# Value tiles stored unsplit and unpadded, and split or spread per batch where they are read

**Profiler page.** How to read it: one execution, slowest core, us unless ns; L and a number is a source line. 1 busy time by engine, 2 the same in 40 slices (tenths; PEclk the granted TensorE clock), 3 DMA queues, 4 the chain that set the end, 5 groups by cost and what they waited for, 6 DMA issues and landing times.

```text
span 883.3 us, 19868 instructions
## 1 busy us (share of the span) xinstructions
PE 794.7 (90%) x7215; PEld 655.9 (74%) x7232; DVE 658.4 (75%) x1506; ACT 429.6 (49%) x889; POOL 465.7 (53%) x584
## 2 busy tenths in 40 slices
PE   6986689999999989878789999999999988999986
PEld 4565567777777766556557888888887778999975
DVE  2543567677778798884889989998888776866774
ACT  4421136555656555754656555555544543444432
POOL 3003256776677656762436566566555674555430
PEclk9997799999999999987869999999999998999988
DMA  8293998678767766344432222222213000122232
GB/s 266 87 379 124 173 162 138 103 155 133 122 109 127 129 96 104 81 114 103 100 66 59 55 59 57 59 56 56 59 44 83 11 3 8 39 71 76 81 114 90
DMA packets 86815, 87.14 MB, mean 99 GB/s; under 512 B 23543, under 2 KB 81017, under 8 KB 86461
## 3 DMA queue, kind: packets, MB, share of 16 engines
q1 hardware_dynamic: 82954, 79.59, 41.6%
q10 hardware_dynamic: 3764, 6.29, 1.9%
HBM read 30.82 MB, written 16.75 MB: 54 GB/s over the span
## 4 chain that ended last, share of the span: by engine, by line
PE 64%; DVE 16%; issue 5%; ACT 4%; POOL 1%; SPq 1%; DMA 1%; DVEq 0%; ACTq 0%
PE a_misc L85 15%; PE a_pair L85 11%; PE a_s L904 8%; PE a_s L671 4%; PE a_pair L695 3%; PE a_pair L865 3%; PE a_pair L850 3%; PE a_pair L713 3%; PE a_s L669 3%; PE a_pair L1003 3%; PE a_s L85 2%; PE a_s L827 2%; DVE a_rest L1314 2%; ACT a_parts L1041 2%; DVE c_z L1403 1%
## 5 line engine op out<-in xcount | busy, mean ns | idle before, releaser
L1299 DVE TENSOR_REDUCE a_nm<-a_s 128x2 f32<-128x512 f32 (+1 forms) x192 | 127.6, 680 | 60.5 <-PE a_s L671 58.7
L1808 POOL TENSOR_TENSOR c_hidden<-c_hid,c_hidden 128x256 fp32r<-128x256 f32 x128 | 95.8, 748 | 138.8 <-DVE c_hid L1541 138.6
L1070 ACT ACTIVATE a_pT<-a_pair 128x512 f32<-128x512 f32 x192 | 113.7, 597 | 94.1 <-PE a_pair L695 87.6
L1167 ACT ACTIVATE a_pT<-a_pair 77x512 f32<-77x512 f32 x128 | 75.9, 593 | 146.9 <-PE a_pair L850 142.3
L904 PE MATMUL a_s<-c_w,c_hidden 128*128 128x256 f32 x768 | 118.0, 293 | 0.0
L85 PE MATMUL a_pair<-c_fxh,c_w 128*128 128x256 f32 x512 | 100.9, 289 | 10.5 <-DVE c_hid L1541 10.3
L1713 POOL TENSOR_SCALAR_AFFINE_SELECT a_pT<-a_pT 128x256 f32<-128x256 f32 (+1 forms) x192 | 91.0, 493 | 18.7 <-ACT a_pT L1070 18.7
L904 PEld LDWEIGHTS a_s<-c_w,c_hidden 128*128 128x128 f32 x768 | 99.3, 191 | 0.7 <-issue 0.4
L85 PEld LDWEIGHTS a_pair<-c_fxh,c_w 128*128 128x128 f32 x512 | 79.5, 192 | 13.0 <-DVE c_hid L1541 12.9
L1541 DVE TENSOR_SCALAR c_hid<-a_pair,ff_b_col 128x256 f32<-128x256 f32 x128 | 61.3, 480 | 30.4 <-ACT c_hidden L1193 30.2
L671 PE MATMUL a_s<-a_sk,a_sq 96*128 96x256 bf16 (+1 forms) x512 | 74.7, 248 | 7.9 <-DMA a_sk<-a_parts 3.5
(11 more groups left out here) (241 smaller groups left out, 2145.9 us busy)
## 6 DMA issues: line engine op xcount, KB each, us to landing
a_sq<-a_parts SPq DMA_DIRECT2D x96, 128.0 KB, 4.4
a_sk<-a_parts SPq DMA_DIRECT2D x96, 128.0 KB, 4.6
a_sq<-c_parts SPq DMA_DIRECT2D x96, 128.0 KB
g_vv<-vv_rows SPq DMA_DIRECT2D x16, 308.0 KB
vv_rows<-x_vv SPq DMA_DIRECT2D x9, 512.0 KB, 3.3
x<-in_xT SPq DMA_DIRECT2D x16, 256.0 KB, 5.9
res<-in_x SPq DMA_DIRECT2D x16, 256.0 KB, 5.7
out<-g_fin SPq DMA_DIRECT2D x16, 256.0 KB, 2.1
```

The source lines that it names most:

```text
L1070: nc.scalar.activation(pT[g % NPT][:], stps[g % 2][:], ACT.Exp).then_inc(s_exp, 1)
L1167: nc.scalar.activation(pT[g % NPX][0:SC], st_ps[0:SC, :], ACT.Exp).then_inc(c_exp, 1)
L1299: nc.vector.tensor_reduce(nm[c % 2][:, QT * heads[0] + qt:QT * heads[-1] + qt + 1:QT], sps[g % 2][:].rearrange("p (h k) -> p h k", h=len(h ...
L1808: nc.gpsimd.tensor_tensor(hl(m), hid[n % NHID][:], f32(hh(m)), ALU.subtract).then_inc(c_hl, 1)
```

**Starting point.**

| | before |
|---|---|
| time, median of three runs | 887.15 us |
| profiled execution: time, span | 885.0 us, 883.3 us |
| TensorE busy | 794.7 us (90%) |
| VectorE busy | 658.4 us (75%) |
| ScalarE busy | 429.6 us (49%) |
| GpSimd busy | 465.7 us (53%) |
| DMA packets, bytes | 86815, 87.14 MB |
| packets under 512 B | 23543 |

**Computes.**

```python
def multihead(q_in, k_in, v_in, wq, wk, wv, wo, causal):
    q, k, v = q_in @ wq.T, k_in @ wk.T, v_in @ wv.T      # then split in 16 heads of 16
    scores = jnp.einsum('bqhd,bkhd->bhqk', q, k)          # minus 1e10 above the diagonal if causal
    att = jax.nn.softmax(scores / 16, axis=-1)
    return jnp.einsum('bhqk,bkhd->bqhd', att, v).reshape(B, Sq, D) @ wo.T

h = layernorm(x + multihead(x, x, x, ..., causal=True), ln1_g, ln1_b)
h = layernorm(h + multihead(h, ctx, ctx, ..., causal=False), ln2_g, ln2_b)
h = layernorm(h + relu(h @ ff_w1.T + ff_b1) @ ff_w2.T + ff_b2, ln3_g, ln3_b)

qp, kp, vp = h @ Wq + bq, ctx @ Wk + bk, ctx @ Wv + bv
w = softmax(qp @ kp.T / 16)
xo = w @ vp
gate = concatenate((qp, xo)) @ Wg + bg
out = xo * mask * sigmoid(gate) + h
```

**Patch.** The gated values are copied once from PSUM (ScalarE) and stored as plain float32, 512 columns; the low part on VectorE is gone from the first stage. The cross values are stored as 256 columns without the ones. Both have rings of four tiles with four shared semaphores. In the cross loop the values of a batch are loaded into a 16-of-every-32-columns view of the tile, whose ones columns are those that the causal part wrote. In the gated loop each batch's values are loaded raw into the place of a causal probability tile (free once the last cross values are used), ScalarE makes the high part and GpSimd the low part, in slot 1 of each gated iteration.

```diff
@@ context_products
-    vs = [at(f"vs{i}", [P, H, 2 * DH], F32, place) for i, place in enumerate(("raw_ca_wq", "raw_ca_wo"))]
-    vv = [at(f"vv{i}", [P, 2, 2 * D], F32R, place) for i, place in enumerate(("ca_wq0", "ca_wo0"))]
+    vs = [at(f"vs{i}", [P, D], F32, ("raw_ca_wq", "raw_ca_wo")[i // 2], 4 * D * (i % 2)) for i in range(NRING)]
+    vv = [at(f"vv{i}", [P, 2 * D], F32, place) for i, place in enumerate(("ca_wq0", "ca_wq1", "ca_wo0", "ca_wo1"))]
...
-                sp.wait_ge(s_vvl, i + 1)
-                sp.dma_start(d.vv[i * P:i * P + r], f32(vv[i % 2][0:r].rearrange("p x c -> p (x c)"))).then_inc(vv_stored[i % 2], 16)
+                sp.wait_ge(s_vvc, i + 1)
+                sp.dma_start(d.vv[i * P:i * P + r], vv[i % NRING][0:r]).then_inc(t.value_stored[i % NRING], 16)
                 sp.wait_ge(s_vsc, i + 1)
-                sp.dma_start(d.vc[i * P:i * P + r], vs[i % 2][0:r].rearrange("p h c -> p (h c)")).then_inc(vs_stored[i % 2], 16)
+                sp.dma_start(d.vc[i * P:i * P + r], vs[i % NRING][0:r]).then_inc(t.value_stored[i % NRING], 16)
...
-                atleast(pe, s_vvl, i - 1)
+                atleast(pe, s_vvc, i - 1)
...
-                atleast(act, vv_stored[i % 2], 16 * (i // 2))
-                nc.scalar.activation(vv[i % 2][0:r, 0, :], tps[i % 2][0:r, :], ACT.Copy).then_inc(s_vvh, 1)
+                atleast(act, t.value_stored[i % NRING], 16 * 2 * (i // NRING))
+                nc.scalar.activation(vv[i % NRING][0:r], tps[i % 2][0:r, :], ACT.Copy).then_inc(s_vvc, 1)
...
-                dve.wait_ge(s_vvh, i + 1)
-                nc.vector.tensor_tensor(vv[i % 2][0:r, 1, :], tps[i % 2][0:r, :], f32(vv[i % 2][0:r, 0, :]), ALU.subtract).then_inc(s_vvl, 1)
                 dve.wait_ge(s_vs, i + 1)
-                atleast(dve, vs_stored[i % 2], 16 * (i // 2))
-                nc.vector.tensor_copy(vs[i % 2][0:r, :, 0:DH], vps[0:r, 0:D].rearrange("p (h d) -> p h d", d=DH)).then_inc(s_vsc, 1)
+                atleast(dve, t.value_stored[i % NRING], 16 * 2 * (i // NRING))
+                nc.vector.tensor_copy(vs[i % NRING][0:r], vps[0:r, 0:D]).then_inc(s_vsc, 1)
@@ causal_cross_feed_gated
+    raw_vv = [gat(f"raw_vv{i}", [SC, 2 * D], F32, f"a_pT{i}") for i in range(ND)]
...
-                sp.dma_start(vc[c % NSTK].rearrange("p h c -> p (h c)"), d.vc[c * SC:(c + 1) * SC]).then_inc(c_stacked[c % NSTK], 16)
+                sp.dma_start(vc[c % NSTK][:, :, 0:DH], d.vc[c * SC:(c + 1) * SC].rearrange("s (h d) -> s h d", d=DH)).then_inc(c_stacked[c % NSTK], 16)
...
+                if c == 0:
+                    sp.wait_ge(c_av, 4 * B)
                 if c >= ND:
-                    sp.wait_ge(g_xo, c - ND + 1)
-                sp.dma_start(f32(gvv[c % ND][0:SC].rearrange("p x c -> p (x c)")), d.vv[c * SC:(c + 1) * SC]).then_inc(g_value[c % ND], 16)
+                    sp.wait_ge(g_vl, c - ND + 1)
+                sp.dma_start(raw_vv[c % ND][:], d.vv[c * SC:(c + 1) * SC]).then_inc(g_value[c % ND], 16)
...
                 pe.wait_ge(g_ptl, c + 1)
-                pe.wait_ge(g_value[c % ND], 16 * (c // ND + 1))
+                pe.wait_ge(g_vl, c + 1)
...
+            def value_high(c):
+                if not real(c):
+                    return
+                act.wait_ge(g_value[c % ND], 16 * (c // ND + 1))
+                if c >= ND:
+                    act.wait_ge(g_xo, c - ND + 1)
+                nc.scalar.activation(gvv[c % ND][0:SC, 0, :], raw_vv[c % ND][:], ACT.Copy).then_inc(g_vh, 1)
...
+                if k == 1:
+                    value_high(e - 1)
...
+            def value_low(c):
+                if not real(c):
+                    return
+                pool.wait_ge(g_vh, c + 1)
+                nc.gpsimd.tensor_tensor(gvv[c % ND][0:SC, 1, :], raw_vv[c % ND][:], f32(gvv[c % ND][0:SC, 0, :]), ALU.subtract).then_inc(g_vl, 1)
...
+                if k == 1:
+                    value_low(e - 1)
...
-        d.vc = nc.dram_tensor("vc_rows", (CT, H * 2 * DH), F32).ap()
+        d.vc = nc.dram_tensor("vc_rows", (CT, D), F32).ap()
...
-        d.vv = nc.dram_tensor("vv_rows", (CT, 4 * D), F32).ap()
+        d.vv = nc.dram_tensor("vv_rows", (CT, 2 * D), F32).ap()
```

More of the change, by code:

```diff
@@ L111, in context_products @@
     fold = sb("fold", [P, B, 2, KT, SCE], F32R)
-    at = lambda n, s, ty, place: nc.alloc_sbuf_tensor_at("x_" + n, s, ty, offset=t.place[place])
-    vs = [at(f"vs{i}", [P, H, 2 * DH], F32, place) for i, place in enumerate(("raw_ca_wq", "raw_ca_wo"))]
-    vv = [at(f"vv{i}", [P, 2, 2 * D], F32R, place) for i, place in enumerate(("ca_wq0", "ca_wo0"))]
+    NRING = len(t.value_stored)
+    at = lambda n, s, ty, place, off=0: nc.alloc_sbuf_tensor_at("x_" + n, s, ty, offset=t.place[place] + off)
+    vs = [at(f"vs{i}", [P, D], F32, ("raw_ca_wq", "raw_ca_wo")[i // 2], 4 * D * (i % 2)) for i in range(NRING)]
+    vv = [at(f"vv{i}", [P, 2 * D], F32, place) for i, place in enumerate(("ca_wq0", "ca_wq1", "ca_wo0", "ca_wo1"))]
     const_zeroed, const_made = sem("const_zeroed"), sem("const_made")
@@ L125, in context_products @@
     small, c_loaded = sem("x_small"), [sem("x_ctx") for _ in range(NC)]
[L126 to L129, removed]
+    names = ("pads", "ch", "cl", "wh", "wl", "k", "kp1", "kr", "kp2", "kp3", "wkq", "wkqh", "wkql", "a", "ah", "al", "w2", "w2h", "w2l", "wqg",
+             "wqgh", "wqgl", "vec", "colv", "rowa", "rowb", "rowh", "rowl", "cb", "cbf", "cbh", "cbl", "vv", "vvc", "vs", "vsc")
+    (s_pads, s_ch, s_cl, s_wh, s_wl, s_k, s_kp1, s_kr, s_kp2, s_kp3, s_wkq, s_wkqh, s_wkql, s_a, s_ah, s_al, s_w2, s_w2h, s_w2l, s_wqg,
+     s_wqgh, s_wqgl, s_vec, s_colv, s_rowa, s_rowb, s_rowh, s_rowl, s_cb, s_cbf, s_cbh, s_cbl, s_vv, s_vvc, s_vs,
      s_vsc) = (sem("x_" + n) for n in names)
     k_stored, a_stored, g_stored, row_stored, cb_stored = (sem("x_stored_" + n) for n in ("k", "a", "g", "row", "cb"))
-    vv_stored, vs_stored = t.vv_stored, t.vs_stored
     split = [("cwk", cwk[0][:], cwk[1][:], 1.0), ("cwv", cwv[0][:], cwv[1][:], 1.0), ("wv", wvv[0][:, :, 0:D], wvv[1][:, :, 0:D], 1.0),
@@ L347, in _ @@
             nc.vector.tensor_tensor(wqg[:, 1, :, :], two(fps[0]), f32(wqg[:, 0, :, :]), ALU.subtract).then_inc(s_wqgl, 1)
-            dve.wait_ge(s_ones, 2)
             for i in range(NTOK):
                 r = rows_of(i)
-                dve.wait_ge(s_vvh, i + 1)
-                nc.vector.tensor_tensor(vv[i % 2][0:r, 1, :], tps[i % 2][0:r, :], f32(vv[i % 2][0:r, 0, :]), ALU.subtract).then_inc(s_vvl, 1)
                 dve.wait_ge(s_vs, i + 1)
-                atleast(dve, vs_stored[i % 2], 16 * (i // 2))
-                nc.vector.tensor_copy(vs[i % 2][0:r, :, 0:DH], vps[0:r, 0:D].rearrange("p (h d) -> p h d", d=DH)).then_inc(s_vsc, 1)
+                atleast(dve, t.value_stored[i % NRING], 16 * 2 * (i // NRING))
+                nc.vector.tensor_copy(vs[i % NRING][0:r], vps[0:r, 0:D]).then_inc(s_vsc, 1)
                 if 3 + i < len(split):
@@ L360, in _ @@
         def _(pool):
-            for v in vs:
-                nc.gpsimd.memset(v[:, :, DH:2 * DH], 1.0).then_inc(s_ones, 1)
             nc.gpsimd.memset(f32(fold[:, :, :, :, SC:SCE]), 0.0).then_inc(s_pads, 1)
@@ L498, in causal_cross_feed_gated @@
     names = ("nmr", "half", "onef", "one", "pad", "z", "zg", "h", "ht", "xh", "xl", "sc", "max", "exp", "rec", "p", "pt", "pth", "ptl",
-             "gates", "xo", "fact", "gated", "fin")
+             "gates", "xo", "fact", "gated", "fin", "vh", "vl")
     (g_nmr, g_half, g_onef, g_one, g_pad, g_z, g_zg, g_h, g_ht, g_xh, g_xl, g_sc, g_max, g_exp, g_rec, g_p, g_pt, g_pth, g_ptl,
-     g_gates, g_xo, g_fact, g_gated, g_fin) = (sem("g_" + n) for n in names)
+     g_gates, g_xo, g_fact, g_gated, g_fin, g_vh, g_vl) = (sem("g_" + n) for n in names)
     real = lambda b: 0 <= b < B
@@ L611, in _ @@
                     if n == 4:
-                        for v in (*t.vv_stored, *t.vs_stored):
-                            sp.wait_ge(v, 16 * (t.value_tiles // 2))
+                        for i, v in enumerate(t.value_stored):
+                            sp.wait_ge(v, 16 * 2 * len(range(i, -(-CT // P), len(t.value_stored))))
                         for w, src in t.next_weights:
@@ L1928, in program @@
                 t.x = [sb(f"x{i}", [P, KT, S], F32, ctx) for i in range(2)]
-                t.vv_stored = [whole.enter_context(nc.semaphore(f"vv_stored_{i}")) for i in range(2)]
-                t.vs_stored = [whole.enter_context(nc.semaphore(f"v_stored_{i}")) for i in range(2)]
-                t.value_tiles = -(-CT // P)
+                t.value_stored = [whole.enter_context(nc.semaphore(f"value_stored_{i}")) for i in range(4)]
                 t.x_loaded = [whole.enter_context(nc.semaphore(f"x_first_{i}")) for i in range(2)]
```

**Predicted.** The prediction took the context stage's value loop to be bound by its stores. From 887.15 us it took 7 us off there and added 1 us for later costs, giving 881.0 us, range 877.0 to 887.0.

**Outcome.** Change in run time: -0.31%.

The changed kernel takes 884.77 us (median of 20 runs, 882.6 to 888.04) against 887.91 us for the kernel before (20 runs beside it, 884.71 to 893.79). The ratio is 0.9969, 95% interval 0.9956 to 0.9983: about 3 us faster, where 6 were forecast. The time lies inside the range given; the size of the gain was missed.

A forecast was written before the change was run, and what follows sets the result against it.

The forecast's parts named there:

- Context stage: Value loop of ten tiles, bound by stores: should run at TensorE's pace, last store near 64.6 instead of 71.65 us, 7 us earlier.
- The shift passed the barrier one to one: Causal stage, which starts behind a barrier after the context value loop: expected to move earlier one to one with it.
- Cross stage: Values scattered by head on loading delay the queue; queries load over an iteration ahead, so 0 to 2 us charged over the stage.
- the 5 us that the estimate feared: Cross stage queue: 77 x 16 pieces of 64 bytes estimated to add some 5 us per batch ahead of the queries.
- The prediction's rate per small piece: Cross stage: each 64-byte piece assumed to cost the queue about what a key piece does; six key loads took 4.22 us.
- Gated stage: ScalarE's added 0.6 us per batch nearly free, GpSimd's about 1.3 us can push a feed-forward low part back: 0.5 to 1 us charged.

**Why the prediction had the direction right and the size wrong.**

**Context stage, forecast 7 us earlier: right.** The value loop was bound by stores that held two buffers. The prediction had the last store of the loop at 64.6 us; it came at 63.09 us against 71.65 us before, of which 1.1 us lay ahead of the loop in that execution. The causal stage started 8.9 us earlier. With only the cross values stored unpadded in four buffers and scattered on loading, ScalarE still waited 6.33 us for a gated store and the time did not move (885.16 against 885.18 us), so the gain comes from the gated values stored once in four buffers. The shift passed the barrier one to one, as forecast.

**Cross stage, charged 0 to 2 us for scattered value loads: nothing was due.** The 16 x 1232 pieces raised the packets under 512 B from 23543 to 43255, and a load's issue from 0.54 to 0.86 us, not by the 5 us that the estimate feared. The loads of cross values kept their distance of 21.0 us from batch to batch with that part alone. The prediction's rate per small piece, taken from the key loads, was the wrong scale: six key loads held the queue 4.25 us, 0.7 us each, and one load of 1232 pieces 0.86 us, which suggests that the queue's time goes with the number of loads far more than with their pieces. The Trainium skill, "DMA: Bandwidth & Descriptors", section "Specifications", asks for transfers of at least 512 B for line rate. The engines were busy about a quarter of the time in this stage (0.27 of 500 to 520 us with that part alone, 0.26 before), so a lower rate ended no wait here, if there was one: no run measured the rate of these loads.

**Gated stage, charged 0.5 to 1 us for the split of the values: the failed step.** The prediction took ScalarE's 0.6 us as free, and saw in GpSimd's 1.3 us only its length. Measured by the lead (how much earlier the same instruction starts than in the kernel before), 10.5 us had been won at 715 us and 0.9 us was left at the end. With both parts of the split cut to two columns from batch 3 on, the kernel took 878.42 us, a ratio to the kernel before of 0.9924 (0.9895 to 0.9953) against 0.9969 (0.9956 to 0.9983) for the whole change: about 4 us is the split. With the identical work, but ScalarE's high part made one batch earlier, the ratios were 0.9928 (0.9902 to 0.9953) and, with the first batch kept in place, 0.9933 (0.9911 to 0.9954): over 3 us came back with no work removed. The sum carried 1 us for the cross and the gated stage together, less than the middle of its two charges (1.75 us), and gives 881.15, not 881.0 us; neither slip explains the miss.

**So the main cause of the small gain** is where the subtraction stands in GpSimd's order. It waits for ScalarE's high part. That copy stands behind the gate of the batch before and the copy of the transposed probabilities, and for the gate ScalarE waits until TensorE is done (42.0 us in 16 waits). So GpSimd stood still for 37.7 us in 15 waits, up to 5.4 us each, with the feed-forward's low parts queued behind it. Neither the wait nor the work costs much alone. With both parts cut short GpSimd still waited 37.1 us, and the kernel was about 4 us faster; with the low part alone cut short and a wait of 40.1 us kept, the time was 880.19 us, too uncertain to tell by itself (ratio 0.9942, 0.9908 to 0.9975). With the work kept and most of the wait gone (10.9 us in 2 waits left) it was as low, 880.25 us. So the reading is that wait plus 1.27 us overruns GpSimd's slack. The traces show where: the hidden rows come late to VectorE and TensorE, which idled 2.4 us for them between 735 and 842 us, and at the end TensorE waited 2.1 us for the last batch's low part itself. With the high part ahead, both were gone. ScalarE's busy time is not the cause: with its copy alone cut from 0.63 to 0.20 us the kernel took 886.68 us.

The prediction looked at ScalarE's waits for VectorE's maxima in the gated part (32.9 us) and took them for slack of whatever is added there. It passed over the wait ahead of the new copy, 38.8 us in 16 waits before the change, which holds the copy back, and did not ask who would wait for ScalarE in its turn:

```profile
ACT g_gate L1267 <- PE a_pair L1003: 38.8, 16, 3.4
POOL g_vv L1852 <- ACT g_vv L1273: 37.7, 15, 5.4
```

The first row is of the kernel before, the second of the changed one.

**What the clock adds, and what stays open.** In the changed kernel the granted clock averaged 0.91 from 780 to 800 us, where before it was 1.00. TensorE's own lead, read at the transposes of two gated iterations one after the other, fell from 7.2 to 5.7 us there (790.97 against 783.78 us, then 800.85 against 795.15 us). The dip lies between two small holes in TensorE's work (0.65 us before 774.6 us, 0.60 us before 797.1 us), and with the high part one batch ahead both holes and dip were absent. But that the holes bring the dip is not shown: with the low part alone cut short the clock averaged 0.83 from 790 to 800 us, though TensorE had not waited for hidden rows since 753 us.

```profile
779.60:799.60 20.00, 18.95 (x133) 17.89 (x132) 13.95 (x33) 9.16 (x25) 11.07 (x11) 0.91 0.16 46
```

This is the row of the changed kernel: stretch, length, then busy time of TensorE, its weight loads, VectorE, ScalarE, GpSimd, granted clock, DMA share, GB/s. The kernel with the high part ahead and the first batch's in place lost lead only after 837 us, where the last gated batches run alone. TensorE stood 2.52 us there for VectorE's gated rows (1.29 us before), and then ran at the lower level:

```profile
833.00:837.00 4.00, 1.48 (x8) 1.25 (x9) 3.63 (x16) 0.42 (x3) 0.00 (x0) 0.72 0.00 0
837.00:841.00 4.00, 4.00 (x16) 3.52 (x15) 2.54 (x4) 1.77 (x5) 2.15 (x2) 0.50 0.50 145
841.00:845.00 4.00, 4.00 (x18) 3.50 (x16) 1.01 (x2) 1.38 (x3) 1.77 (x2) 0.50 0.02 4
845.00:849.00 4.00, 4.00 (x19) 3.84 (x20) 2.72 (x6) 2.27 (x7) 1.02 (x1) 0.58 0.45 128
```

A granted 0.50 is 1.2 of 2.4 GHz. The Trainium skill ("TensorE: Matmul & The Clock Gate", section "What's actually happening") names two states of this clock, 1.2 and 2.4 GHz; the rows agree, if the values between are averages over a stretch with both. Over the 12 us from 837 us the clock averaged 0.53, and over the corresponding 12 us before (845.3 to 857.3 us) 0.90. An estimate from these figures: 12 us times 0.37 is 4.4 us of TensorE's work, where the hole was only 1.2 us longer. So most of the 5 us lost at the end of this execution goes with the clock. Why it fell for longer is open.

The clock also accounts for a loss that is no part of the split. Between 715 and 737 us the lead fell by 1.3 us in the changed kernel, with both parts cut short, and with the cross values alone changed, which adds nothing to the gated part. In these three the granted clock was 0.83 in the 10 us from 704.5, 705.5 and 713.5 us. It was 1.00 in the corresponding 10 us before the change and with the high part ahead, where no lead was lost. Why it fell in some executions and not in others is open as well.

**What to carry to other kernels.**

Before adding a dependent pair of operations to two engines that run in order, ask not only whether each has idle time, but what stands ahead of the producer and what stands behind the consumer: the consumer's engine waits for all that stands ahead of the producer, waits included. Shifting the producer by one iteration, with the work unchanged, won back most of what the work had cost. And follow an early gain through the trace by the same instruction in both timelines: it shows the stretch where it is spent.

**What had not been expected of the hardware.**

A load split into 1232 pieces of 64 bytes held the issuing queue for only 0.86 us, 0.3 us more than one of 77 rows of 2 KB (0.54 us), and did not lengthen a loop in which the DMA engines are a quarter busy. The granted clock can take a different course in two kernels, or two executions, over a stretch where they do the same work. With the cross values alone changed, the same instructions gained 1.5 us between 350 and 489 us (lead 0.4 to 1.9 us), and in the changed kernel 1.7 us (8.7 to 10.4 us). The granted clock over the 100 us from 370 us was 0.85 with the cross values alone changed, and 0.81 before; over the corresponding 100 us from 361 us it was 0.85 in the changed kernel. With the high part ahead it was 0.81 there and the lead did not grow (9.5 to 9.4 us), so the early start alone does not decide it. A gain of 1 to 2 us in one profiled execution can therefore be the clock's alone, and the median of many runs is needed beside it.
